# Table rounding and zero fills in small paced pieces, three K staging buffers, scatters interleaved with shared-expert work, weight centring through ScalarE

## The edit

- Table rounding goes in 120 pieces of 128 x 1024 over chunks 5 to 14, spread between the chunk's other steps; each waits on GpSimd until TensorE has reached its place in the list of fills.
- Zero fills go in 24 pieces of 512 KB over chunks 4 to 11, on GpSimd's queue in place of SyncE's, paced in the same way.
- K has three staging tiles, not two.
- The loads of the second x chunk, of the last two weight tiles and of the first chunk of the other sequence come later in the start, and are paced too.
- The column means are copied by ScalarE from PSUM to a bf16 tile, and VectorE subtracts from there; the bank is free after the copy.
- 88 units of fill weight, not 40, precede the first attention step.
- The scatters (SR, SC), the gate-weight sum (WM, COEF) and the first routed weight load (WR 0) stand between the fills of the first two shared-expert blocks, where they stood ahead of them all.

```diff
@@ chunk_steps
     L += [("K", c, 0), ("K", c, 1), ("KS", c, 0)]
+    if c == 0:
+        L += [("XL", "own", 1)]
...
     if c == 0:
-        L += [("CM", 2)]
+        L += [("WL", 4), ("CM", 2)]
...
     if c == 0:
-        L += [("CM", 3)]
+        L += [("CM", 3), ("WL", 5)]
...
     if c == 0:
-        L += [("CM", 4)]
+        L += [("CM", 4), ("XL", "oth", 0)]
...
+def merge(*lists):
+    at = [((k + 0.5) / len(l), z, k, x) for z, l in enumerate(lists) for k, x in enumerate(l)]
+    return [x for _, _, _, x in sorted(at, key=lambda q: q[:3])]
+
+
 def chunk_extra(c):
     L = []
-    if 4 <= c < 8:
-        L += [("ZF", 3 * (c - 4) + n) for n in range(3)]
+    Z = [("ZF", 3 * (c - 4) + n) for n in range(3)] if 4 <= c < 12 else []
...
-    if 6 <= c < 15:
-        L += [("PR", n) for n in range(30) if 6 + n * 9 // 30 == c]
+    R = [("PR", 12 * (c - 5) + n) for n in range(12)] if 5 <= c < 15 else []
...
-    return L
+    return merge(L, Z, R)
...
-    B = [("RK",), ("WM",)] + [("RO", n) for n in range(17, N_RO)]
-    return L + spread(A + B, ln_steps((12, 13, 14, 15))) + [("R1D",), ("WR", 0)] + [("XT", 0), ("XT", 1)] + \
-        [("SR", 0)] + \
-        [x for t in range(16) for x in ((("SR", t + 1), ("SC", t)) if t < 15 else (("SC", t),))] + [("COEF",)]
+    B = [("RK",)] + [("RO", n) for n in range(17, N_RO)]
+    return L + spread(A + B, ln_steps((12, 13, 14, 15))) + [("R1D",), ("XT", 0), ("XT", 1)]
+
+
+def scatter_steps():
+    L = [("SR", 0)]
+    for t in range(16):
+        L += ([("SR", t + 1)] if t < 15 else []) + [("SC", t)]
+    return L + [("WM",), ("COEF",), ("WR", 0)]
...
+        if tb == 1:
+            L = spread(L, scatter_steps())
...
-    P = [("XL", "own", 0), ("WL", 0), ("WL", 1), ("WL", 2), ("WL", 3), ("XL", "own", 1)]
+    P = [("XL", "own", 0), ("WL", 0), ("WL", 1), ("WL", 2), ("WL", 3)]
...
-    P += [("WL", 4), ("WL", 5), ("XL", "oth", 0)]
...
-            while lead < 40:
+            while lead < 88:
...
+PACE = {}
+_nf = 0
+for _s in PLAN:
+    if _s in FIDX:
+        _nf += 1
+    if _s[0] in ("ZF", "PR", "WL", "XL"):
+        PACE[_s] = _nf
...
 def on_act(s):
-    return s[0] == "V" and s[1] < 8
+    return s[0] == "CM" or (s[0] == "V" and s[1] < 8)
...
-    kst = [sb(r1, f"kst{k}", [128, 2, 512], BF16) for k in range(2)]
+    kst = [sb(r1, f"kst{k}", [128, 2, 512], BF16) for k in range(3)]
@@ VectorE
                 w = wqkv_sb[step[1]]
-                v.tensor_tensor(w[:, :, :], w[:, :, :], bass.AP(bank, 0, [[512, 128], [0, 8], [1, 512]]),
-                                ALU.subtract).then_inc(M["fill_d"], 1)
+                released(v, step)
+                v.tensor_tensor(w[:, :, :], w[:, :, :],
+                                bass.AP(pt[step[1]], 0, [[1024, 128], [0, 8], [1, 512]]),
+                                ALU.subtract).then_inc(M["cm_v"], 1)
...
-                if hp % 2 == 0 and n >= 2:
-                    v.wait_ge(M["ks%d" % (n % 2)], 16 * (n // 2))
-                v.tensor_tensor(kst[n % 2][:, hp % 2, :], bank[:, :], rb[c % 2][:, :], ALU.mult)\
+                if hp % 2 == 0 and n >= 3:
+                    v.wait_ge(M["ks%d" % (n % 3)], 16 * (n // 3))
+                v.tensor_tensor(kst[n % 3][:, hp % 2, :], bank[:, :], rb[c % 2][:, :], ALU.mult)\
                     .then_inc(M["fill_d"], 1)
@@ ScalarE
+            if kind == "CM":
+                after_fill(s, step)
+                s.activation(pt[step[1]][:, 0, :], bank[:, :], AF.Copy).then_inc(M["fill_a"], 1)
@@ GpSimd
             elif kind == "WL":
                 w = step[1]
+                if PACE[step]:
+                    g.wait_ge(M["fill_pe"], PACE[step])
...
+            elif kind == "ZF":
+                n = step[1]
+                if n == 0:
+                    g.wait_ge(M["z_g"], 1)
+                g.wait_ge(M["fill_pe"], PACE[step])
+                g.dma_start(out=bass.AP(xs_d, n * 256 * D, [[2 * D, 128], [1, 2 * D]]),
+                            in_=qc[3][:, 0:4, :]).then_inc(M["zf"], 16)
             elif kind == "PR":
-                n = step[1]
+                n, q = step[1] // 4, 1024 * (step[1] % 4)
+                g.wait_ge(M["fill_pe"], PACE[step])
...
-                    g.dma_start(out=tb_d[k][128 * e:128 * e + 128, :],
-                                in_=(eg, eu, ed)[k][128 * e:128 * e + 128, :]).then_inc(M["tbr"], 16)
+                    g.dma_start(out=tb_d[k][128 * e:128 * e + 128, q:q + 1024],
+                                in_=(eg, eu, ed)[k][128 * e:128 * e + 128, q:q + 1024]).then_inc(M["tbr"], 16)
@@ SyncE
-            elif kind == "ZF":
-                n = step[1]
-                if n == 0:
-                    sy.wait_ge(M["z_g"], 1)
-                sy.dma_start(out=bass.AP(xs_d, n * 512 * D, [[4 * D, 128], [1, 4 * D]]),
-                             in_=qc[3][:, :, :]).then_inc(M["zf"], 16)
```

More of the change, by code:

```diff
@@ L33 @@
 SEM_NAMES = (
-    "c_in", "c_v", "z_g", "zf", "gw_in", "fill_pe", "fill_d", "fill_a",
+    "c_in", "c_v", "cm_v", "z_g", "zf", "gw_in", "fill_pe", "fill_d", "fill_a",
     "wl0", "wl1", "wl2", "wl3", "wl4", "wl5",
     "x0", "x1", "x2", "sq_v", "vt_v", "vr_v", "rs_g", "dg_v",
-    "ks0", "ks1", "vs0", "vs1", "kv0", "kv1", "kv2", "kv3",
+    "ks0", "ks1", "ks2", "vs0", "vs1", "kv0", "kv1", "kv2", "kv3",
     "s_pe", "e_a", "m_v", "p_pe", "ce_v", "nb_v", "cx_v",
@@ L540, in tensor_program @@
                 if c == 0:
-                    released(t, ("CM", hp // 4))
+                    t.wait_ge(M["cm_v"], 1 + hp // 4)
                 w = wqkv_sb[hp // 4]
@@ L549, in tensor_program @@
                 if c == 0:
-                    released(t, ("CM", 2 + hv))
+                    t.wait_ge(M["cm_v"], 3 + hv)
                 for dc in range(8):
@@ L557, in tensor_program @@
                 if c == 0:
-                    released(t, ("CM", 4 + hf))
+                    t.wait_ge(M["cm_v"], 5 + hf)
                 for hp in range(4):
@@ L710, in vector_program @@
                 bank = psF[f % 2]
-                if kind not in ("V",) or not on_act(step):
+                if not on_act(step):
                     after_fill(v, step)
@@ L784, in vector_program @@
                 if c == 12:
-                    v.wait_ge(M["zf"], 16 * 12)
+                    v.wait_ge(M["zf"], 16 * 24)
                 dst = qc[i][:, 4 * hf:4 * hf + 4, cq * 128:cq * 128 + 128]
@@ L1079, in vector_program @@
             elif kind == "R1D":
+                for b in range(3):
+                    v.wait_ge(M["ks%d" % b], 16 * ((64 - b + 2) // 3))
                 for b in range(2):
-                    v.wait_ge(M["ks%d" % b], 16 * 32)
                     v.wait_ge(M["vs%d" % b], 16 * 16)
@@ L1142, in scalar_program @@
                 bank = psF[FIDX[step] % 2]
-            if kind == "V" and on_act(step):
+            if kind == "CM":
+                after_fill(s, step)
+                s.activation(pt[step[1]][:, 0, :], bank[:, :], AF.Copy).then_inc(M["fill_a"], 1)
+            elif kind == "V" and on_act(step):
                 _, c, hv, j = step
@@ L1159, in scalar_program @@
                     s.wait_ge(M["p_pe"], (u - NPT) // 2 + 1)
+                elif u == 0:
+                    s.wait_ge(M["cm_v"], 6)
                 s.activation(pt[u % NPT][:, :, n0:512],
@@ L1199, in gpsimd_program @@
                         after_fill(g, ("Q", c - 2, 1))
+                    elif c == 1:
+                        g.wait_ge(M["fill_pe"], PACE[step])
                     src = c
@@ L1203, in gpsimd_program @@
                         after_fill(g, ("ST", "oth", c - 1))
+                    elif PACE[step]:
+                        g.wait_ge(M["fill_pe"], PACE[step])
                     src = 16 + c
@@ L1214, in gpsimd_program @@
                     .then_inc(M["rs_g"], 1)
+            elif kind == "ZF":
+                n = step[1]
+                if n == 0:
+                    g.wait_ge(M["z_g"], 1)
+                g.wait_ge(M["fill_pe"], PACE[step])
+                g.dma_start(out=bass.AP(xs_d, n * 256 * D, [[2 * D, 128], [1, 2 * D]]),
+                            in_=qc[3][:, 0:4, :]).then_inc(M["zf"], 16)
             elif kind == "PR":
-                n = step[1]
+                n, q = step[1] // 4, 1024 * (step[1] % 4)
+                g.wait_ge(M["fill_pe"], PACE[step])
                 if n < 6:
                     hv = n // 3
-                    g.dma_start(out=sh_d[n, :, :], in_=(sg, su, sd)[n % 3][hv, :, :]).then_inc(M["shr"], 16)
+                    g.dma_start(out=sh_d[n, :, q:q + 1024], in_=(sg, su, sd)[n % 3][hv, :, q:q + 1024])\
+                        .then_inc(M["shr"], 16)
                 else:
                     e, k = (n - 6) // 3, n % 3
-                    g.dma_start(out=tb_d[k][128 * e:128 * e + 128, :],
-                                in_=(eg, eu, ed)[k][128 * e:128 * e + 128, :]).then_inc(M["tbr"], 16)
+                    g.dma_start(out=tb_d[k][128 * e:128 * e + 128, q:q + 1024],
```

(12 more changed lines are left out.)

## The program it belongs to

```python
xn = _layernorm(x, axis=-1)
x = x + attn(xn) + ffn(xn)
# attn
q, k, v = xn @ Wq, xn @ Wk, xn @ Wv          # 16 heads of 64
scores = einsum('bhqd,bhkd->bhqk', q, k) / 8   # causal
ctx = softmax(scores) @ v ; out = ctx @ Wo + bo
# ffn
scores = sigmoid(xf @ gate_w.T + lb_bias)
topw, topi = top_k(scores, 2) ; topw /= topw.sum(-1) + 1e-8
for e in range(8):
    sel = (topi == e).any(-1)
    wmean = (topw * (topi == e)).sum() / max((topi == e).sum(), 1)
    out += where(sel, mlp_e(xf) * wmean, 0)
out += mlp_shared(xf)                          # silu(x@g) * (x@u) @ d, inner width 1024
```

## Where the time went without the edit

| | |
|---|---|
| time, median of 3 | 2417.22 us (2416.11 to 2419.77) |
| profiled execution: time, span of its slowest core | 2421.95 us, 2420.1 us |
| spans of the eight cores | 2385.3 to 2420.1 us |
| TensorE matmul busy | 2030.0 us (84%) |
| ScalarE, VectorE, GpSimd busy | 1263.1, 921.8, 335.8 us |
| software queue (GpSimd's) | 196.21 MB, 34.8% of 16 engines' span |
| hardware queue (SyncE's) | 159.74 MB, 24.1% |
| table rounding, before | 30 DMAs of 128 x 4096, 2 MB read and 1 MB written each |
| zero fills, before | 12 DMAs of 1024 KB, median 18.4 us to landing |

### One profiled run, no edit

How to read it: one execution, slowest core, us unless ns; L and a number is a source line. 1 busy time by engine, 2 the same in 40 slices (tenths; PEclk the granted TensorE clock), 3 DMA queues, 4 the chain that set the end, 5 groups by cost and what they waited for, 6 DMA issues and landing times.

```text
span 2420.1 us, 36195 instructions; the slowest of 8 cores (2385.3 to 2420.1 us)
## 1 busy us (share of the span) xinstructions
PE 2030.0 (84%) x14457; PEld 845.8 (35%) x14652; DVE 921.8 (38%) x1998; ACT 1263.1 (52%) x1478; POOL 335.8 (14%) x458
## 2 busy tenths in 40 slices
PE   4688589683999499999999768499999999999895
PEld 1344234231333133333333222133334444444331
DVE  3433245341554254333334442132323434343454
ACT  0101144332666266777777675266666666666450
POOL 1000000000000000000000013400122222222341
PEclk9799799896999699999999989699999999999997
DMA  9153665979378655675643286532464674745784
GB/s 149 39 118 91 196 166 145 144 161 165 88 169 110 138 100 116 169 148 137 145 122 96 94 256 177 174 79 85 134 198 139 202 199 114 222 122 156 215 282 161
DMA packets 177047, 358.27 MB, mean 148 GB/s; under 512 B 86064, under 2 KB 119088, under 8 KB 165168
## 3 DMA queue, kind: packets, MB, share of 16 engines
q0 software_dynamic: 44320, 196.21, 34.8%
q1 hardware_dynamic: 132560, 159.74, 24.1%
HBM read 359.02 MB, written 132.12 MB: 203 GB/s over the span
## 4 chain that ended last, share of the span: by engine, by line
PE 65%; issue 10%; DMA 9%; DVE 5%; POOL 4%; ACT 3%; another core or an unknown queue 3%; SPq 0%; POOLq 0%; DVEq 0%; ACTq 0%
PE psS L578 10%; PE psF L552 9%; PE psC L599 9%; PE psF L544 7%; PE psF L654 7%; PE psR L608 5%; DMA k_sp<-kst 4%; PE psF L665 4%; PE psF L633 3%; ACT pt L1160 3%; PE psF L562 2%; PE psF L642 2%; DMA v_sp<-vst 2%; POOL yb L1325 1%
## 5 line engine op out<-in xcount | busy, mean ns | idle before, releaser
L1160 ACT ACTIVATE pt<-psS,nsh 128x1024 bf16<-128x1024 f32 (+13 forms) x1280 | 1169.1, 954 | 758.6 <-PE psS L580 742.0
L578 PE MATMUL psS<-qc,ring 64*128 64x512 bf16 (+13 forms) x1280 | 404.8, 347 | 46.3 <-ACT pt L1160 27.3
L580 PE MATMUL psS<-qc,ring 64*128 64x512 bf16 (+13 forms) x1280 | 405.2, 347 | 0.0
L599 PE MATMUL psC<-pt,ring 128*64 128x512 bf16 (+13 forms) x2560 | 350.5, 354 | 34.6 <-DVE pt L798 32.3
L544 PE MATMUL psF<-xr,wqkv 128*128 128x512 bf16 x974 | 248.3, 401 | 78.5 <-DVE kst L771 70.7
L552 PE MATMUL psF<-wqkv,xr 128*128 128x512 bf16 x949 | 235.9, 390 | 24.1 <-DVE kst L771 7.7
L608 PE MATMUL psR<-pt,ones_bf 128*32 128x512 bf16 (+13 forms) x2560 | 231.7, 352 | 0.0
L771 DVE TENSOR_TENSOR kst<-psF,rb 128x512 bf16<-128x512 f32 x128 | 88.0, 687 | 332.7 <-PE psF L544 190.9
L578 PEld LDWEIGHTS psS<-qc,ring 64*128 64x128 bf16 x1280 | 102.6, 93 | 301.1 <-issue 177.3
L599 PEld LDWEIGHTS psC<-pt,ring 128*64 128x64 bf16 x2560 | 91.7, 108 | 226.0 <-issue 173.6
L544 PEld LDWEIGHTS psF<-xr,wqkv 128*128 128x128 bf16 x1024 | 96.4, 102 | 207.3 <-DVE kst L771 74.7
(11 more groups left out here) (176 smaller groups left out, 1957.1 us busy)
## 6 DMA issues: line engine op xcount, KB each, us to landing
ring<-k_sp SPq DMA_DIRECT2D x80, 512.0 KB
ring<-v_sp SPq DMA_DIRECT2D x80, 512.0 KB
xr<-x_ch POOLq DMA_DIRECT2D x32, 1024.0 KB, 11.5
yr_d<-st POOLq DMA_DIRECT2D x96, 256.0 KB
k_sp<-kst SPq DMA_DIRECT2D x64, 256.0 KB, 7.5
v_sp<-vst SPq DMA_DIRECT2D x32, 512.0 KB, 8.1
xs_d<-qc SPq DMA_DIRECT2D x12, 1024.0 KB, 18.4
xo<-x_own SPq DMA_DIRECT2D x16, 512.0 KB, 7.2
```

What stands on the lines that cost most here:

```text
L578: t.matmul(psS[u % 2][:, n0:512], ring[pc % 4][0:64, 0, kc:kc + 128], qc[i][0:64, hp, n0:512], start=True, stop=True, tile_position=(0, 0))
L580: t.matmul(psS[u % 2][:, 512 + n0:1024], ring[pc % 4][64:128, 0, kc:kc + 128], qc[i][64:128, hp, n0:512], start=True, stop=True, tile_posi ...
L599: t.matmul(psC[64 * h:64 * h + 64, n0:512], ring[pc % 4][:, 1, vc + 64 * h:vc + 64 * h + 64], pt[u % NPT][:, h, n0:512], start=(kt == 0), ...
L1160: s.activation(pt[u % NPT][:, :, n0:512], psS[u % 2][:, :].rearrange("p (h n) -> p h n", h=2)[:, :, n0:512], AF.Exp, scale=0.125, bias=nsh ...
```

## A guess before measuring

The prediction took TensorE to bound the kernel where undisturbed, with long waits behind transfers elsewhere. K staging 74, scatters 50 and start 15 summed to 139 us: 2417 - 139 = 2278 us, 8 times in 10 between 2215 and 2345.

## Timing with the edit

New time over old: 0.9456, so faster.

The changed kernel took 2290.3 us (median of four executions, 2285.3 to 2418.63), against 2418.49 us for the kernel before. The ratio is 0.9456, with a 95% interval of 0.9418 to 0.9494: 5.4%, about 132 us.

What follows compares the result with a forecast made beforehand.

Steps and rivals of the forecast that it cites:

- TensorE bounds the quiet middle: From 860 to 1300 us, TensorE limits the kernel: busy 409.22 of 440 us at the full clock.
- K staging, 74 us: K projections: of TensorE's 111.0 us waiting for VectorE's kst writes, two thirds go, 74 us; some long stores remain.
- The two means: K staging: a third tile allows stores two more fills of time; small paced pieces keep queues from filling ahead.
- Scatters, 50 us: Shared down projection (42.9 us wait behind 16 scatters) and gate-weight sum (14.5): 50 of 57.4 us saved.
- Start, 15 us: 30 to 60 and 230 to 290 us: later weight loads, shorter subtraction, more fills return 15 of 37.9 us idle.
- The higher clock: Whole kernel: fewer stalls may raise the clock and add some gain; no size given.
- The other side, 2440 us through GpSimd's one queue in order: GpSimd's paced waits and scatters delay x loads, stores, accumulator loads; many short TensorE waits, about 2440 us; slower overall: 0.04.

## Looking back

### Why the prediction was right

The forecast of 2278 us with a range of 2215 to 2345 met 2290 us: about 132 us faster by the ratio, where 139 were summed. The main cause of the measured gain is that VectorE, and TensorE behind it, no longer stands for long at K's stores (the transfers that empty the staging tiles kst to DRAM): VectorE's waits for them fell from 127.9 to 30.2 us (median of the eight cores), and the waits of TensorE that lead back to them from 92.7 to 16.6, which is 76 of the 123.2 us by which all of TensorE's waits fell. Putting back two tiles alone cost 47 us, putting back the old table rounding and zero fills alone 34 us. (Costs of an edit are differences of ratios to the kernel before, which ran beside each, times about 2421 us, its time.)

- **TensorE bounds the quiet middle: right.** Of the 440 us in the middle of the kernel that were 409.2 us busy, 415.6 us are busy now, at a granted clock of 1.00 in both.
- **K staging, 74 us: the size right, the working right only by luck.** The prediction took TensorE's waits for VectorE's write into kst, 70.7 + 40.3 = 111.0 us, laid them all to K's stores, and took two thirds away. The waits that lead back to K's stores did fall by 76 us. But two of its readings were wrong and offset each other. The 40.3 us stood behind a load of x_own (VectorE waited 44.1 us for it), held in SyncE's queue behind a V store that took 36.9 us beside three roundings; a third K tile cannot touch that wait, and it is 20.6 us now. And waits of TensorE at the mask, 20.2 us in one of them, stood behind K's stores and were not counted. The two means were not two small helps either. The third tile alone, in the kernel before, won 25 us and left a wait of 30.5 us behind a K store; with the old roundings in the changed kernel, three tiles left one of 30.0 us. VectorE's 127.9 us of waits for K's stores are 81.3 with the third tile alone, 91.2 with all of the change but the third tile, and 30.2 with both.
- **Scatters, 50 us: right.** The waits for st, the running sums, nearly all at the shared down projection, fell from 38.8 to 6.8 us and the 14.1 us at the gate-weight sum to none, 46.1 in all; with the old order put back alone the kernel lost 37 us, at a median of 2332.5, and a wait of 39.4 us stood there again.
- **Start, 15 us: mis-sized.** With the old load order, subtraction and lead (the fills ahead of the first attention step) alone the kernel lost 35 us. Its price had been read from the idle time of two stretches, 30 to 60 and 230 to 290 us, 37.9 us; on the slowest cores they are only 5 and 7 us less idle now. On the median core the loss with the old start is 15 us by the last Q product of chunk 0, 21 by that of chunk 3 and 33 at the end, so most of it lies outside the two stretches. The waits for the weight tiles fell from 13.9 to 5.7 us. Those for the first pieces of attention went from 12.5 us to none, but little was won by that: a wait of 24.6 us on the slowest core stands in their place, behind a load of x_own that SyncE issues right after the same pieces. One subtraction went from 4.42 us (operand in PSUM) to 2.29 us (bf16 operand), with 0.60 us for ScalarE's copy ahead of it. The Trainium skill, page "VectorE: DVE Perf Modes", section "Why PSUM operands drop a tier", says that an fp32 operand in PSUM keeps VectorE at its base rate; these two durations agree, though the operand's place and its type changed together.
- **What the sum left out: new waits for x_own.** In chunks 4 to 7 TensorE now waits 37.3 us behind loads of x_own (none before, on any core; medians of the eight cores here), some of it at the broadcast of the softmax sums, which waits 23.1 us in all, 11.1 before. This uses up what the K stores (32.4 to 10.8 us) and the first pieces gave back there: the stretch takes 282.9 us, 280.1 before. With the old roundings and zero fills put back it takes 271.6 us and no wait behind x_own is left; with the small pieces unpaced these waits are 40.4 us. So they come with the small pieces and their places, not with the pacing; whether with their size, number, place or queue was not tried. The higher clock that the prediction left unpriced came too, but small: on core 7 the same matmuls are busy for 2041.7 us, 2056.6 before.
- **The other side, 2440 us through GpSimd's one queue in order: it did not come.** TensorE's only wait for a load on GpSimd's queue of x is the first one, 9.4 us, as before (10.3 on the same core), and 4.6 us remain at the shared down projection. What it did meet more, the loads of x_own, are on SyncE's queue.

The four parts, each undone alone, cost 47, 34, 37 and 35 us, 153 together, for a change worth 132. The third tile shows the same the other way round, 25 us alone and 47 on top; but the intervals reach some 16 us either way where there is one, and the two times of the other runs lie up to 16 us apart, so the excess alone would prove nothing.

### What to carry to other kernels

A wait for a small store is to be read together with what was queued beside it: a bulk copy off the critical path, with three transfers of 1 MB issued within two microseconds, set the two longest waits before the shared experts, one at a K store and one, through a V store and SyncE's queue, at a load that had nothing to do with it, and splitting and pacing it was worth 34 us where a buffer was worth 25 to 47. One more buffer took away the shorter waits but not the one behind a store that a burst held (38.7 us before, 32.8 with the buffer alone), so the two are to be tried together and undone one by one. On an engine that works in order, what one blocked step costs is spread over several lines of the wait view, and a line names the last instruction, not the transfer that held it: a wait is priced only when it has been followed one engine further back.

### What was not expected of the hardware

Typical latency rose while the stalls fell. Over the whole span of the slowest core a K store's median from issue to landing (KB each, median us), before and then changed, is

```profile
k_sp<-kst SPq DMA_DIRECT2D x64, 256.0 KB, 7.5
```

```profile
k_sp<-kst SPq DMA_DIRECT2D x64, 256.0 KB, 11.0
```

The median is 3.5 us longer, and yet VectorE's waits for these stores are a quarter of what they were (127.9 and 30.2 us, median core). The longest store took between 46.6 and 63.2 us before, core by core, and takes between 26.6 and 33.9 now: what costs time is the few long stores, not the usual one. The mean granted clock of core 7 went from 0.937 to 0.960 with the same matmuls.
